# One 8 KB transfer per head set for the spread maxima, one load per image for images 0 to 3

**Trace summary.** How to read it: one execution, slowest core, us unless ns; L and a number is a source line. 1 busy time by engine, 2 the same in 40 slices (tenths; PEclk the granted TensorE clock), 3 DMA queues, 4 the chain that set the end, 5 groups by cost and what they waited for, 6 DMA issues and landing times.

```text
span 167.5 us, 3918 instructions
## 1 busy us (share of the span) xinstructions
PE 157.7 (94%) x1484; PEld 122.9 (73%) x1484; DVE 104.2 (62%) x264; ACT 111.8 (67%) x259; POOL 53.4 (32%) x126
## 2 busy tenths in 40 slices
PE   6999999899899999999979999898998999999992
PEld 3799889799687766877668687775657756678982
DVE  0246887778879847853785687468668561054353
ACT  3277866877565793779565677687555677976950
POOL 6263987556362330252113401331000000225200
DMA  5993000000000000000001000000000100000012
GB/s 137 254 414 138 4 4 0 0 6 0 0 4 0 4 0 4 4 0 4 0 6 35 0 4 5 1 8 31 0 4 4 37 2 4 4 0 0 0 67 94
DMA packets 3009, 5.36 MB, mean 32 GB/s; under 512 B 432, under 2 KB 1968, under 8 KB 2992
## 3 DMA queue, kind: packets, MB, share of 16 engines
q1 hardware_dynamic: 2848, 5.05, 9.0%
q10 hardware_dynamic: 144, 0.08, 0.2%
HBM read 3.95 MB, written 1.05 MB: 30 GB/s over the span
## 4 chain that ended last, share of the span: by engine, by line
PE 83%; DVE 6%; DMA 4%; ACT 3%; SPq 1%; issue 1%; POOL 1%; DVEq 0%
PE psum L690 10%; PE psum L658 9%; PE psum L679 9%; PE psum L586 4%; PE psum L606 4%; PE psum L453 4%; DVE nmax L1173 4%; PE psum L512 3%; PE psum L634 3%; PE psum L731 2%; PE psum L701 2%; PE psum L717 2%; PE psum L577 2%; PE psum L543 2%; PE psum L752 2%; PE psum L753 2%
## 5 line engine op out<-in xcount | busy, mean ns | idle before, releaser
L1173 DVE TENSOR_REDUCE nmax<-psum 128x4 f32<-128x1024 f32 x32 | 38.2, 1217 | 9.8 <-PE psum L658 9.6
L940 ACT ACTIVATE pT<-psum 128x1024 f32<-128x1024 f32 x32 | 31.8, 1023 | 11.9 <-PE psum L679 11.9
L679 PE MATMUL psum<-qk 32*128 32x256 f32 (+1 forms) x256 | 17.8, 395 | 1.8 <-DVE nmax L1173 1.0
L658 PE MATMUL psum<-qk 16*128 16x256 f32 (+1 forms) x256 | 18.2, 399 | 0.0
L690 PE MATMUL psum<-pT,vaug_all 128*32 128x256 f32 x256 | 16.9, 385 | 0.3 <-ACT pT L940 0.3
L679 PEld LDWEIGHTS psum<-qk 32*128 32x128 f32 (+1 forms) x256 | 12.0, 184 | 4.8 <-issue 3.2
L658 PEld LDWEIGHTS psum<-qk 16*128 16x128 f32 (+1 forms) x256 | 11.6, 184 | 4.0 <-issue 1.5
L419 POOL TENSOR_SCALAR nb<-nmax,e 128x1 f32<-128x1 f32 x16 | 6.0, 384 | 25.9 <-DVE nmax L1148 25.9
L361 POOL COPY zE<-zE 128x17 f32<-128x17 f32 x8 | 1.8, 219 | 37.6 <-ACT zE L956 37.6
L355 POOL TENSOR_TENSOR rstd<-vare,half 128x1 f32<-128x1 f32 x16 | 8.9, 557 | 10.7 <-DVE vare L1132 10.4
L690 PEld LDWEIGHTS psum<-pT,vaug_all 128*32 128x32 f32 x256 | 6.8, 109 | 7.3 <-issue 2.5
(11 more groups left out here) (167 smaller groups left out, 367.9 us busy)
## 6 DMA issues: line engine op xcount, KB each, us to landing
out<-x SPq DMA_DIRECT2D x8, 128.0 KB, 2.0
tab<-in_weights SPq DMA_DIRECT2D x1, 644.0 KB, 9.3
tab<-in_weights SPq DMA_DIRECT2D x1, 576.0 KB, 6.2
xin<-in_x SPq DMA_DIRECT2D x2, 256.0 KB, 7.1
x0T<-in_xT SPq DMA_DIRECT2D x1, 512.0 KB, 7.4
xin<-in_x SPq DMA_DIRECT2D x1, 512.0 KB, 8.1
qk<-stage_all SPq DMA_DIRECT2D x32, 4.0 KB
x0T<-in_xT SPq DMA_DIRECT2D x1, 384.0 KB, 4.7
```

The costliest lines, as they stand in the source:

```text
L658: last = mm(bank[(b0, b1)[j // 2] + j % 2][:, u * TOK:(u + 1) * TOK], at[:, u, 0, :], at[:, :, 1, :], start=True, stop=True)
L679: last = mm(bank[(b0, b1)[j // 2] + j % 2][:, m * TOK:(m + 1) * TOK], at[:, m, 1, :], at[:, :, 0, :], start=True, stop=True)
L940: go(pT[g](i)[:, 2 * k:2 * k + 2].rearrange("p j m t -> p j (m t)"), pair(home["st", g, i][k]), ACT.Exp).then_inc(s["exp" + "EO"[g]], 1)
L1173: v.tensor_reduce(nmax2(i)[:, g, :, 2 * k:2 * k + 2], pair(home["sm", g, i][k]).rearrange("p j (u m) -> p u j m", u=TILES), AX.X, ALU.max, ...
```

**Starting point.**

| quantity | value |
|---|---|
| median of 3 runs | 168.19 us (168.10 to 168.77) |
| profiled execution, its own time | 169.27 us |
| its span | 167.5 us |
| PE busy | 157.7 us (94%), 1484 matmuls |
| DVE / ACT / POOL busy | 104.2 / 111.8 / 53.4 us |
| chain that ended last, by engine | PE 83%, DVE 6%, DMA 4%, ACT 3%, SP queue 1%, issue 1%, POOL 1% |
| DMA packets | 3009, 5.36 MB |

**Task.**

```python
x = _L0_conv_ref(x, ...)     # non-local block, pooled keys; its input is the transposed image
x = _L1_conv_ref(x, ...)     # group norm, one-head attention
x = _L2_conv_ref(x, ...)     # group norm, eight-head attention:
#   scores = softmax(einsum('bcq,bck->bqk', q, k) * hd ** -0.5);  o = einsum('bqk,bck->bqc', scores, v)
x = _L3_conv_ref(x, ...)     # Hartley transform, block MLP, Hartley transform
```

**Modification.** Columns of `nmax2` are ordered (set, head, tile) instead of (set, tile, head), so that the eight staged rows of a set go to their places in `qk` by one transfer of 8 KB instead of two of 4 KB; the semaphore counts follow. The reduction in `nmax2_out` reads the same values with heads ahead of tiles. Of the transposed input, images 0 to 3 come from an array of their own with each image contiguous, in four loads of 128 KB where there were one of 128 KB and one of 384 KB; images 4 to 7 come from a second array in one load. Table part 1 is issued by the ACT queue behind part 0, no longer by SP between the images. The compute orders of all engines are as before.

```diff
-            return s[f"x0T{(0, 1, 1, 1, 4, 4, 4, 4)[i]}"]
+            return s[f"x0T{min(i, 4)}"]
...
-            def load_x(i, n):
-
-                sp.dma_start(x0T_all[:, i:i + n], xT[:, i:i + n]).then_inc(s[f"x0T{i}"], 16)
+            def load_x(i):
+
+                sp.dma_start(x0T(i), xT[i]).then_inc(s[f"x0T{i}"], 16)
+
+            def load_rest():
+                sp.dma_start(x0T_all[:, 4:], xT_rest).then_inc(s["x0T4"], 16)
...
-                for u in range(TILES):
-                    sp.dma_start(qk[g](i)[row:P:32, u], stage_all[HEADS * g + QUADS * u:HEADS * g + QUADS * u + QUADS, i % SLOTS]
-                                 ).then_inc(s[f"rows{name}{i % SLOTS}"], 16)
+                sp.dma_start(qk[g](i)[row:P:32], stage_all[HEADS * g:HEADS * g + HEADS, i % SLOTS]
+                             ).then_inc(s[f"rows{name}{i % SLOTS}"], 16)
...
-            load_x(0, 1)
-            load_table(sp.dma_start, 1)
-            load_x(1, 3)
+            load_x(0); load_x(1); load_x(2); load_x(3)
             load_table(sp.dma_start, 2)
             load_tokens(0, 2)
-            load_x(4, 4)
+            load_rest()
...
-                pe.wait_ge(s[f"rows{'EO'[g]}{i % SLOTS}"], 32 * (i // SLOTS + 1))
+                pe.wait_ge(s[f"rows{'EO'[g]}{i % SLOTS}"], 16 * (i // SLOTS + 1))
...
             load_table(nc.scalar.dma_start, 0)
+            load_table(nc.scalar.dma_start, 1)
...
-                v.tensor_reduce(nmax2(i)[:, g, :, 2 * k:2 * k + 2],
-                                pair(home["sm", g, i][k]).rearrange("p j (u m) -> p u j m", u=TILES),
+                v.tensor_reduce(nmax2(i)[:, g, 2 * k:2 * k + 2, :],
+                                pair(home["sm", g, i][k]).rearrange("p j (u m) -> p j u m", u=TILES),
                                 AX.X, ALU.max, negate=True).then_inc(s["nmax" + "EO"[g]], 1)
```

More of the change, by code:

```diff
@@ L122, in table, with build @@
     return full
-def build(nc, x, xT, weights, out):
+def build(nc, x, xT, xT_rest, weights, out):
     with ExitStack() as ctx:
@@ L211, in build @@
         vaug_all = sb("vaug_all", [P, SLOTS, TILES, HEADS, 32])
-        nmax2 = ring("nmax2", [P, SETS, TILES, QUADS])
+        nmax2 = ring("nmax2", [P, SETS, QUADS, TILES])
         stage_all = sb("stage_all", [TILES * HEADS, SLOTS, 2, P])
@@ L236, in build @@
         home = {}
-        produced = """tab0 tab1 tab2 tab3 tab4 x0T0 x0T1 x0T4 xin0 xin2 xin4
+        produced = """tab0 tab1 tab2 tab3 tab4 x0T0 x0T1 x0T2 x0T3 x0T4 xin0 xin2 xin4
             filled w0s fold_b b_rd wide_b fold_vo vo_rd halves mlp_ab fold_in fold1_rd fold2t_rd fold2_rd c_rd w2n fold_b2 b2_rd wide_b2 fold_o2 o2_rd
@@ L667, in nt @@
                 pe.wait_ge(s["nmaxO"], 2 * i + 2)
-                tr(bank[b][0:TILES * HEADS, 0:P], nmax2(i).rearrange("p g u j -> p (g u j)"), ident).then_inc(s["nmaxT"], 1)
+                tr(bank[b][0:TILES * HEADS, 0:P], nmax2(i).rearrange("p g j u -> p (g j u)"), ident).then_inc(s["nmaxT"], 1)
             def st(i, g, b0, b1, *marks):
@@ L1262 @@
     tokens = inputs["x"].reshape(IMAGES, TILES, P, C)
+    turned = tokens.reshape(IMAGES, TOK, C).transpose(0, 2, 1)
     arrays = {"in_x": np.ascontiguousarray(tokens.transpose(2, 0, 1, 3)),
-              "in_xT": np.ascontiguousarray(tokens.reshape(IMAGES, TOK, C).transpose(2, 0, 1)), "in_weights": table(inputs)}
-    x, xT, weights = (nc.dram_tensor(name, a.shape, F32, kind="ExternalInput").ap() for name, a in arrays.items())
+              "in_xT": np.ascontiguousarray(turned[:4]),
+              "in_xT_rest": np.ascontiguousarray(turned[4:].transpose(1, 0, 2)), "in_weights": table(inputs)}
+    x, xT, xT_rest, weights = (nc.dram_tensor(name, a.shape, F32, kind="ExternalInput").ap() for name, a in arrays.items())
     out = nc.dram_tensor("out", (P, IMAGES, TILES, C), F32, kind="ExternalOutput").ap()
-    build(nc, x, xT, weights, out)
+    build(nc, x, xT, xT_rest, weights, out)
     got = run_bass_kernel_spmd(nc, [arrays], core_ids=[0])
```

**Effect.** Run time went down by 1.5%.

| quantity | before | after |
|---|---|---|
| median of 6 runs | 168.48 us (168.05 to 169.19) | 166.50 us (165.97 to 166.84) |
| ratio, 95% interval | | 0.9851 (0.9814 to 0.9888) |
| profiled execution, its own time | 169.27 us | 166.55 us |
| its span | 167.5 us | 164.8 us |
| PE / DVE / ACT / POOL busy | 157.7 / 104.2 / 111.8 / 53.4 us | 156.3 / 104.7 / 111.7 / 53.2 us |

The kernel became faster by 1.5%, 2.0 us by the medians and 2.5 us by the ratio of the runs that were taken beside each other. The busy time of PE is 1.4 us less, that of DVE 0.5 us more. Of the 2.7 us between the two spans about half is therefore less waiting of PE (8.5 us against 9.8 us of span not busy); the other half is busy time, nearly all of it ahead of the eight-head layer, where PE ran slower in the trace before.

A forecast was written before the change was run, and what follows sets the result against it. The prediction took PE as the bound almost everywhere the change acts. From 168.19 us it took 0.5 us for the spread and 0.1 us for the start, giving 167.6 us, between 166.7 and 168.7 us.

The forecast's parts named there:

- the first part of the mechanism: Spread of the maxima on the SP queue: one transfer issues sets 0.57 to over 1 us earlier, so both waits nearly vanish.
- the wait at 57 us: Transposed scores: about 0.3 of 0.35 us to be had, as a DVE reduction ends at 56.69 us.
- at 105.75 us: Transposed scores: the whole 0.41 us wait was taken as gain, as nothing else stood behind it.
- discount: After the transposed scores: of 0.7 us only 0.5 us counted, since PE's later waits on DVE and ACT move only partly.
- the term of the start: Kernel start: table part 0 issued as before, image 1 without a wait; its earlier arrival worth 0.1 us at most.
- only two of the sixteen transposed score groups waited for the spread maxima, 0.8 us together: Transposed scores on PE: the claimed extent of waiting for the spread, 0.8 us in two groups.
- The feared way to the other side: Start: smaller loads delay table part 0, the 0.55 us wait before image 0 about doubles; 168.8 us without the spread's gain.

**Why the prediction was wrong.**

The prediction was 167.6 us, a gain of 0.6 us, between 166.7 and 168.7 us; the change brought 2.0 us by the medians. The result lies 0.2 us below that range. The direction was right, and so was the first part of the mechanism: fewer issues on the SP queue shorten the waits for the spread maxima. Two of its steps also came out in size: of the wait at 57 us 0.3 us was to be had and the trace after gained 0.28 us there, and at 105.75 us 0.41 us was to be had and 0.47 us was gained. But one wait was missed, a discount was wrong, and the term of the start was too small.

**The main cause is the single transfer of the maxima.** With it alone the kernel took 167.14 us against 169.08 us, ratio 0.9896 (0.9847 to 0.9946), 1.8 us by the ratio. The SP queue took about half a microsecond per issue, one after the other. Two sets of an image with two transfers each are a burst of 2.26 us, with one each of 1.09 us. PE had to wait for such a burst at three of its sixteen groups of transposed scores: once for the second issue (it ended at 55.80 us, PE started at 57.03 us) and twice for the fourth (86.07 and 87.31 us; 104.49 and 105.75 us).

**The step that failed: "only two of the sixteen transposed score groups waited for the spread maxima, 0.8 us together".** There were three. The third, 1.04 us, was the longest and stood in the same profile, put down to a DVE reduction. The trace before already had what speaks against it. The order on PE asks, ahead of those scores, for the first of the two reductions of the odd set of image 3 (it started at 84.64 us), and not for the one that the profile named (86.11 + 1.21 = 87.32 us); that one ended 0.01 us after PE started at 87.31 us, so it could not have released it. What did come late was the transfer of the fourth issue of the queue's burst, which ended at 86.07 us. The last-ending neighbour was taken for the releaser because the two ended together. The runs show it in three ways. With one transfer per set the scores started 0.8 us before the reduction ended. In all six kernels with two transfers PE started 1.24 or 1.25 us after the end of the burst of issues, while the end of the reduction lay anywhere from 0.14 us before PE's start to 0.15 us after it. And in two of these six the profile itself puts this wait down to the DMA (three waits, 1.7 us); in the other four it names the reduction. The sum should have been 0.35 + 1.04 + 0.41 = 1.80 us less the 0.2 to 0.3 us that is left; the run with the single transfer alone measured 1.8 us, with an interval of 0.9 to 2.6 us, and the trace after shows 1.56 us in three steps at these places (0.28, 0.81 and 0.47 us).

**The discount failed as well.** I counted 0.5 of 0.7 us, since PE has other images' work behind these groups. Each lead gained at these groups was kept: at the transposed scores of image 3 the trace after was 2.72 us ahead, at the end of the span 2.7 us. PE is busy 94% of the span, and here what let it start sooner shifted all that followed.

**The start was mis-sized: at most 0.1 us was forecast, 0.9 us measured.** With the loads alone changed the kernel took 168.19 us against 169.08 us, ratio 0.9948 (0.9917 to 0.9979). I looked at which wait image 1 had and found none, and took table part 0, for which image 0 waits, as unchanged because it is issued as before. It is, but it is read beside the images. With the same four loads from the old array the gain was gone (ratio 1.0024, 0.9995 to 1.0052), and with all loads as changed but images 1 to 3 awaited together it stayed (0.9924, 0.9895 to 0.9953). So it is the new layout of the arrays that counts, not the number of loads nor the earlier image 1: the images land in 2.9 to 3.2 us from issue instead of 3.8 us, the table part beside them in 2.6 to 2.8 us instead of 3.0 to 3.5 us, and image 0 starts at 3.43 us in the mean of three traces against 4.07 us in five. That is 0.64 us of the 0.9 us. The layout changed for images 4 to 7 too, so how much comes from images 0 to 3 was not measured apart. One rival is open for the rest: PE's slow phase at the start may end early more often with the new loads. The ten runs with the loads alone span 0.85 us, the 25 of before beside them 2.2 us, and the lowest of each lie only 0.18 us apart; one trace per kernel can't show how often the phase is long. Against the gain stand 0.1 to 0.3 us between the first attention output and the eight-head layer, which took 28.0 to 28.2 us in the three traces with the new loads against 27.9 us in the five others. It is not a wait for a load: over the same 194 matmuls PE was busy 27.55 us in the trace after and 27.26 us in the trace before. Why stays open.

**The feared way to the other side did not come.** More small loads at once were to delay table part 0 and cost 0.6 us. With four loads from the old array the ratio was 1.0024 (0.9995 to 1.0052), a size that can't be told from nothing; from the new array the table part landed earlier.

**The size of the difference between the two traces misleads.** They differ by 2.7 us, the medians by 2.0 us. The trace before was an execution in which PE ran the passes of images 1 and 2 at half the pace of the trace after, 1.74 against 0.87 us, and its lead-in from image 0 to the first attention output took 9.51 us against 8.28 us. That is 1.2 of the 2.7 us. The kernel with only the single transfer of the maxima starts with the same code as the kernel before, and there the passes took 1.01 us; over eight traces of eight kernels they took 0.87 to 1.74 us. The Trainium skill, "TensorE: Matmul & The Clock Gate", Part 1, says that the point at which PE warms up differs from run to run of the same kernel. The pair with the same start (1.74 and 1.01 us) agrees with that, and a change at the start is therefore read from medians, not from one pair of traces.

**What to carry to other kernels.**

When a wait has several possible releasers, check the named one against its own end and against what the code waits for: if it ends after the waiting work starts, it did not release it, and a queue that issued a burst of transfers is the next suspect. Where several traces exist, compare distances: the true releaser stays at the same distance from the waiting work (here 1.24 us), the wrong one wanders. Count the place of a transfer in its queue's burst: here the fourth of four small issues began about 1.7 us after the first, so making one transfer of two pays where an engine waits for the last of them. The larger transfer lands later, here by 0.4 us, and that is to be taken off. Loads that gate the start are not independent of the loads beside them: here, where each early load read end to end, the table part beside them landed sooner too.

**What the runs showed of the hardware that was not expected.**

- Four loads of 128 KB in a row, 1 KB per partition, landed in 2.9, 2.9 and 3.2 us (median of the four, in three traces) with the rows end to end in memory and in 3.8 us (one trace) with the rows 8 KB apart. The Trainium skill, "DMA: Bandwidth & Descriptors", Latency and other measured facts, reports losses from row pitches of 2 MiB and more; no run here has such a pitch, and the page says nothing of 8 KB.
- Moving one load of 128 KB from the SP to the ACT queue brought no gain (ratio 1.0017, 0.9983 to 1.0051). The Trainium skill, "DMA: Bandwidth & Descriptors", Rules for kernel authors, says that spreading transfers over queues gives no bandwidth and only saves issue time; the kernel's time agrees, and bandwidth by itself was not measured.
- One issue of 8 KB took 0.52 us on the SP queue (median of 16) and one of 4 KB 0.50 us (median of 32): here the price was per issue, not per byte. From the end of its issue to the start of the work that waited for it, a transfer of 4 KB took 1.24 us (six traces) and one of 8 KB 1.60 and 1.64 us (two traces).
- The profile gives a granted clock of 1.00, which is 2.4 GHz, for the stretch from 6.5 to 8.5 us in which the trace before ran matmuls at half the pace of the trace after. The rows of the matmuls, not the granted clock, show the slow phase there.
